# Second batch's inputs fetched as 32-token blocks and transposed on VectorE instead of TensorE

**Profiler page.** One profiled execution on the slowest core, in us unless ns is written; L12 is line 12 of the kernel. 1 busy time (PEld: TensorE's weight loads), 2 busy tenths in 40 slices (PEclk: granted clock), 3 DMA queues, 4 the chain that ended last, 5 costly groups with the idle time before them and its releaser, 6 DMA issues. The chain is left out here.

```text
span 1055.1 us, 13880 instructions
## 1 busy us (share of the span) xinstructions
PE 1039.8 (99%) x4921; PEld 867.1 (82%) x4921; DVE 784.4 (74%) x1364; ACT 532.1 (50%) x971; POOL 7.6 (1%) x18
## 2 busy tenths in 40 slices
PE   8999999999999999999999999999999999999997
PEld 7889878888888778888889887888888887888886
DVE  5436966776588898787766796777757889887798
ACT  4425874444255443433575387554435544334357
POOL 0000000000000000000000000000000000000001
PEclk9999999999999999999999999999999999999999
DMA  5700121110133232210854222312004322423152
GB/s 162 279 1 20 60 81 40 54 67 21 60 135 125 101 130 111 99 61 12 315 153 121 80 80 80 120 41 74 27 21 160 140 80 100 148 100 113 40 160 80
DMA packets 59326, 101.61 MB, mean 96 GB/s; under 512 B 3102, under 2 KB 38010, under 8 KB 55418
## 3 DMA queue, kind: packets, MB, share of 16 engines
q1 hardware_dynamic: 59168, 100.70, 27.9%
q10 hardware_dynamic: 90, 0.02, 0.0%
HBM read 79.74 MB, written 20.97 MB: 95 GB/s over the span
## 5 line engine op out<-in xcount | busy, mean ns | idle before, releaser
L220 PE MATMUL bank<-hid_hi,w_lo 128*128 128x512 f32 x512 | 201.1, 393 | 3.6 <-DVE acc L1138 2.6
L679 ACT ACTIVATE sbc<-sbc,bias 128x512 f32<-128x512 f32 x112 | 80.9, 725 | 240.0 <-DVE sbc L1113 175.2
L222 PE MATMUL bank<-hid_lo,w_hi 128*128 128x512 f32 x512 | 199.4, 389 | 0.0
L221 PE MATMUL bank<-hid_hi,w_hi 128*128 128x512 f32 x512 | 199.3, 389 | 0.0
L1138 DVE TENSOR_TENSOR acc<-bank,acc 128x512 f32<-128x512 f32 x224 | 153.8, 687 | 54.4 <-PE bank L222 54.2
L220 PE MATMUL bank<-ta_hi,w_lo 128*128 128x512 f32 x448 | 174.8, 390 | 0.0
L222 PE MATMUL bank<-ta_lo,w_hi 128*128 128x512 f32 x448 | 174.4, 389 | 0.0
L221 PE MATMUL bank<-ta_hi,w_hi 128*128 128x512 f32 x448 | 174.3, 389 | 0.0
L1113 DVE TENSOR_TENSOR sbc<-bank,sbc 128x512 f32<-128x512 f32 x144 | 98.1, 686 | 38.8 <-PE bank L222 38.6
L588 ACT ACTIVATE sbc<-bank 128x512 f32<-128x512 f32 x112 | 66.4, 595 | 112.6 <-PE bank L222 112.4
L1032 DVE TENSOR_TENSOR w_lo<-w_raw,w_hi 128x256 fp32r<-128x256 f32 (+1 forms) x176 | 93.7, 562 | 36.6 <-ACT w_hi L588 36.6
(11 more groups left out here) (225 smaller groups left out, 1548.5 us busy)
## 6 DMA issues: line engine op xcount, KB each, us to landing
w_raw<-in_L_cond_mW SPq DMA_DIRECT2D x48, 512.0 KB, 3.5
w_raw<-in_L_cond_cW SPq DMA_DIRECT2D x32, 512.0 KB, 4.4
pre_d<-sbc SPq DMA_DIRECT2D x10, 1024.0 KB, 3.9
sbc<-pre_d SPq DMA_DIRECT2D x10, 1024.0 KB, 7.3
x_raw<-in_x SPq DMA_DIRECT2D x4, 1024.0 KB, 5.6
e_raw<-in_L_cond_W_down SPq DMA_DIRECT2D x8, 512.0 KB, 5.4
e_raw<-in_L_cond_W_up SPq DMA_DIRECT2D x8, 512.0 KB, 4.4
out<-acc SPq DMA_DIRECT2D x16, 256.0 KB, 2.1
```

The lines of the kernel that those rows point to most:

```text
L220: nc.tensor.matmul(dst, w_l, a_h, start=start, stop=False, **kw)
L221: nc.tensor.matmul(dst, w_h, a_h, start=False, stop=False, **kw)
L222: return nc.tensor.matmul(dst, w_h, a_l, start=False, stop=stop, **kw)
L679: nc.scalar.activation(dst, dst, ACT.Gelu, **kw).then_inc(g_done[key], 1)
```

**Timings so far.**

| what | before |
|---|---|
| median of three runs | 1058.02 us |
| profiled execution: its own time, its span | 1056.88 us, 1055.1 us |
| mean granted TensorE clock | 0.998 of full |
| TensorE busy | 1039.8 us, 99% |
| VectorE busy | 784.4 us, 74% |
| ScalarE busy | 532.1 us, 50% |
| DMA queue of SyncE: packets, MB, share of 16 engines | 59168, 100.70, 27.9% |
| TensorE's waits for VectorE's adds into acc | 2.6 us in 6 waits |

**Reference program.**

```python
# x: (8, 256, 512), H = 2048
q, k, v = x @ Wq, x @ Wk, x @ Wv
attn = softmax(einsum('btd,bTd->btT', q, k) * V ** -0.5)
attn_out = einsum('btT,bTd->btd', attn, v) @ Wp + bp
cms_out = gelu(attn_out @ cW1 + cb1) @ cW2 + cb2 + one_hot(codes)[:, None, :]
modifier = gelu(concat([attn_out, cms_out], -1) @ mW1 + mb1) @ mW2 + mb2
x = clip(x + cms_out + modifier, 0.0, 1.0)
h = gelu(einsum('bsh,bhk->bsk', x, W_down[e]) + b_down[e][:, None, :])      # e = expert of each sequence
h = x + einsum('bsk,bkh->bsh', h, W_up[e]) + b_up[e][:, None, :]
out = layernorm(h) * ln_w[e][:, None, :] + ln_b[e][:, None, :]
```

**Patch.** The inputs of pairs 2 and 3 no longer pass through `x_raw` and TensorE. SyncE loads each of them during phase 2 of batch 0 (in iterations 18 and 21) into the 8 KB per partition of `x_blk`, in 16 DMAs. Each moves, for one group q of 32 partitions and one feature tile k, runs of 32 features (128 bytes) of every token, so that 32x32 blocks lie where VectorE's block transpose turns them into the feature-major tile. VectorE transposes one tile of 512 columns at each of eight points, two in each of the iterations 19, 20, 22 and 23, from `x_blk` to `xf`. ScalarE and VectorE then make the high and low parts from `xf` in SBUF; pair 3's are made ahead of attention. The copies into `xs` go, the stores to `xt_d` come from `xf` in iterations 21 and 24, and the waits that stood on `tr_mm` and `xf_done` stand on what frees the same banks now. In iteration 18 VectorE's first-part subtraction of w1 and the eviction `down(3)` change places with their neighbours.

```diff
-        xs = at("xs", W1H + 16 * KB, [P, 2, KT, TB])
+        x_blk = at("x_blk", X0 + 48 * KB, [P, KT * TB])
...
             if b:
-                for h in range(2):
-                    pe_down(pe, n - 2, (h,))
-                    pe_tr(pe, n + 1, (2 * h, 2 * h + 1))
+                pe_down(pe, n - 2)
...
-                    if it == QB + 1 and b + 1 < NBAT and step == 1:
-                        pe_tr(pe, 2 * b + 2)
...
-        def act_x_hi(act, n, tiles=range(4)):
-            for k in (3, 0, 1, 2) if n == 2 else tiles:
-                act.wait_ge(tr_mm[k], n + 1)
-                if n == 2 and k == 3:
-                    act.wait_ge(l2_mm, 8 * (RB - 1))
-                act_copy(x_hi[:, n % 2, k, :], ps[TR_BANK[n] + k][:, :]).then_inc(x_h[k], 1)
+        def act_x_hi(act, n):
+            if n >= 2:
+                act.wait_ge(xf_done, 4 * n + 4)
+                act.wait_ge(l2_mm, 8 * (RB - 3 + n))
+            for k in range(KT):
+                if n < 2:
+                    act.wait_ge(tr_mm[k], n + 1)
+                act_copy(x_hi[:, n % 2, k, :], xf[:, n % 2, k, :] if n >= 2 else ps[TR_BANK[n] + k][:, :]).then_inc(x_h[k], 1)
...
+        def dve_x_lo(dve, n, tiles=range(4)):
+            for k in tiles:
                 dve.wait_ge(x_h[k], n + 1)
-                sub(x_lo[:, n % 2, k, :], ps[TR_BANK[n] + k][:, :], x_hi[:, n % 2, k, :]).then_inc(x_l, 1)
+                src = xf[:, n % 2, k, :] if n >= 2 else ps[TR_BANK[n] + k][:, :]
+                sub(x_lo[:, n % 2, k, :], src, x_hi[:, n % 2, k, :]).then_inc(x_l, 1)
+
+        def dve_x_blocks(dve, n, k):
+            dve.wait_ge(x_in, 32 + 256 * (n - 1))
+            dve.wait_ge(resid_done, 2)
+            nc.vector.transpose(xf[:, n % 2, k, :], x_blk[:, k * TB:(k + 1) * TB]).then_inc(xf_done, 1)
...
+                blocks = {3: (2, 0), 4: (2, 2), 6: (3, 0), 7: (3, 2)}.get(it - 2 * NQ) if b + 1 < NBAT else None
...
-                down(3)
+                if not first_down:
+                    down(3)
+                if turn:
+                    dve_x_lo(dve, 2 * b + 2, (2,))
+                if blocks:
+                    dve_x_blocks(dve, blocks[0], blocks[1])
...
                 down(6)
+                if blocks:
+                    dve_x_blocks(dve, blocks[0], blocks[1] + 1)
...
+        def load_x_blocks(sp, n):
+            rows = x_rows[n * TB:(n + 1) * TB, :].rearrange("(c t) (k f) -> t k c f", t=32, k=KT)
+            for q in range(4):
+                for k in range(KT):
+                    sp.dma_start(x_blk[32 * q:32 * q + 32, k * TB:(k + 1) * TB].rearrange("p (c f) -> p c f", f=32),
+                                 rows[:, k, :, 32 * q:32 * q + 32]).then_inc(x_in, 16)
...
+                if b + 1 < NBAT and it in (2 * NQ + 2, 2 * NQ + 5):
+                    c = (it - 2 * NQ - 2) // 3
+                    sp.wait_ge(p3_mm, QB * b + 2 * NQ)
+                    if c:
+                        sp.wait_ge(xf_done, 12)
+                        sp.dma_start(xt_d[0, :, :], xf[:, 0, :, :].rearrange("p k n -> p (k n)")).then_inc(xd_out, 16)
+                    load_x_blocks(sp, 2 * b + 2 + c)
+                if b + 1 < NBAT and it == 2 * NQ + 8:
+                    sp.wait_ge(xf_done, 16)
+                    sp.dma_start(xt_d[1, :, :], xf[:, 1, :, :].rearrange("p k n -> p (k n)")).then_inc(xd_out, 16)
```

More of the change, by code:

```diff
@@ L291, in pe_tr @@
                         pe.wait_ge(bias_ready, 3)
[L292 to L295, removed]
                 else:
@@ L308, in pe_y @@
             elif n == 3:
-                pe.wait_ge(xf_done, 12)
+                pe.wait_ge(c12_done, QB)
             for k in range(KT):
@@ L434, in pe_down @@
                 if n == 0:
-                    pe.wait_ge(xf_done, 12)
+                    pe.wait_ge((c21_done, c11_done)[m], QB)
                 elif n == 1:
@@ L458, in pe_up @@
                 if n == 0:
-                    pe.wait_ge(xf_done, 12 + t + 1)
+                    pe.wait_ge(y_l, 8 + t + 1)
                 elif n == 1:
@@ L606, in act_w1_first @@
                     act.wait_ge(p3_mm, QB * b)
-                    act.wait_ge(xd_out, 32 * b)
                 act_copy(w1_hi[i % 2][:, 0, :, :], a11).then_inc(w1_h1, 1)
@@ L726, in act_x @@
             act_x_copy(act, n)
-        def act_x_hi(act, n, tiles=range(4)):
-            for k in (3, 0, 1, 2) if n == 2 else tiles:
-                act.wait_ge(tr_mm[k], n + 1)
-                if n == 2 and k == 3:
-                    act.wait_ge(l2_mm, 8 * (RB - 1))
-                act_copy(x_hi[:, n % 2, k, :], ps[TR_BANK[n] + k][:, :]).then_inc(x_h[k], 1)
+        def act_x_hi(act, n):
[6 more added lines that the diff above has]
+                act_copy(x_hi[:, n % 2, k, :], xf[:, n % 2, k, :] if n >= 2 else ps[TR_BANK[n] + k][:, :]).then_inc(x_h[k], 1)
         def act_x_copy(act, n):
-            for c, k in enumerate((3, 0, 1, 2) if n == 2 else range(KT)):
-                act.wait_ge(x_l, 4 * n + c + 1)
-                act_copy((xs if n >= 2 else xf)[:, n % 2, k, :], ps[TR_BANK[n] + k][:, :]).then_inc(xf_done, 1)
+            for k in range(KT):
+                act.wait_ge(x_l, 4 * n + k + 1)
+                act_copy(xf[:, n % 2, k, :], ps[TR_BANK[n] + k][:, :]).then_inc(xf_done, 1)
         def act_tiles(act, landed, n0, bank0, dst, done, tiles=range(4)):
@@ L777, in act_expert_piece @@
                 if part:
-                    act.wait_ge(resid_done, 2)
+                    act.wait_ge(x_l, 16)
+                    act.wait_ge(xd_out, 32)
                 else:
@@ L932, in act_attention @@
                                                  tiles)
-            if b == 0:
+            if b:
                 act_x_hi(act, n)
[L935 to L939, removed]
                 act_xp(act, n - 2)
@@ L943, in act_attention @@
                 act_up_bias(act, n - 2)
+                act_x_hi(act, n + 1)
+            else:
+                act_x_hi(act, n)
+                act_tiles(act, fold_mm, KT, 4, lambda k: aw_hi[1][:, k * V:(k + 1) * V], fold_hi, (KT - 1,))
+                act_x_copy(act, n)
             act_y(act, n)
             if b:
[L946 to L949, removed]
+                act_down(act, n - 2)
             else:
@@ L1150, in dve_t_sum @@
                         dve.wait_ge(ao_done[e], 2 * b + 2)
-                    dve.wait_ge(tr_mm[KT - 1], 2 * b + 2)
+                    dve.wait_ge(tr_mm[KT - 1], 2)
             elif name == "T2":
@@ L1187, in dve_clip @@
                 nc.vector.tensor_scalar(dst, dst, 0.0, 1.0, ALU.max, ALU.min).then_inc(clip_done, 1)
-        def dve_x_lo(dve, n, half=None):
-            order = (3, 0, 1, 2) if n == 2 else range(KT)
-            for k in order if half is None else order[2 * half:2 * half + 2]:
+        def dve_x_lo(dve, n, tiles=range(4)):
+            for k in tiles:
                 dve.wait_ge(x_h[k], n + 1)
-                sub(x_lo[:, n % 2, k, :], ps[TR_BANK[n] + k][:, :], x_hi[:, n % 2, k, :]).then_inc(x_l, 1)
+                src = xf[:, n % 2, k, :] if n >= 2 else ps[TR_BANK[n] + k][:, :]
[4 more added lines that the diff above has]
+            nc.vector.transpose(xf[:, n % 2, k, :], x_blk[:, k * TB:(k + 1) * TB]).then_inc(xf_done, 1)
         def dve_softmax(dve, n):
@@ L1371, in dve_attention @@
                 dve_expert_piece(dve, b - 1, 1)
+                dve_x_lo(dve, n + 1)
             dve_y(dve, n)
             if b:
-                for h in range(2):
-                    dve_h3(dve, n - 2, (h,))
-                    dve_x_lo(dve, n + 1, h)
+                dve_h3(dve, n - 2)
             else:
@@ L1511, in dve_mlp @@
                 first_down = it == 2 * NQ + 2
+                turn = it == QB + 1 and b + 1 < NBAT
+                blocks = {3: (2, 0), 4: (2, 2), 6: (3, 0), 7: (3, 2)}.get(it - 2 * NQ) if b + 1 < NBAT else None
                 if first_down:
@@ L1528, in dve_mlp @@
                 late = pph == 1 or it == 1
-                if 0 < it < QB - 1 and not late:
-                    dve_w1_first(dve, b, it + 1, (0, 1) if first_down else (0, 1, 2))
                 if first_down:
                     down(2)
-                    dve_w1_first(dve, b, it + 1, (2,))
-                else:
+                if 0 < it < QB - 1 and not late:
+                    dve_w1_first(dve, b, it + 1)
+                if not first_down:
                     down(1)
+                if turn:
+                    dve_x_lo(dve, 2 * b + 2, (0,))
                 if old and it != 2:
@@ L1553, in dve_mlp @@
                     down(2)
+                if turn:
+                    dve_x_lo(dve, 2 * b + 2, (1,))
                 if it >= QB and b + 1 == NBAT:
@@ L1557, in dve_mlp @@
                     dve_s_pre(dve, b, it, 5)
+                if first_down:
+                    down(3)
                 if old and pph != 1:
                     dve_hid(dve, b, it - 1, "22")
-                down(3)
+                if not first_down:
+                    down(3)
```

(19 more changed lines are left out.)

**Predicted.** TensorE, busy for 99% of the span, was taken to bound the kernel: 1058 - 3 (transposes) + 14 (waits for the delayed load), less a few us for TensorE's slack, gives 1066 us, range 1052 to 1089.

**After the run.** The kernel needs nearly the same time, 0.32% less.

The changed kernel takes 1052.55 us (median of 8 runs, 1050.55 to 1055.26) against 1055.95 us for the kernel before in the same session: a ratio of 0.9968, 95% interval 0.9959 to 0.9977. That is 3.4 us less (2.4 to 4.3), small but clear of noise. One of the eight runs of the kernel before, at 1153.18 us, was slow and is left out of the ratio; the other seven lie between 1055.05 and 1058.02 us. Forecast were 1066 us and a loss.

A forecast was written before the change was run, and what follows sets the result against it.

The forecast's parts named there:

- the queue delay: Block loads ahead of pre_d's load into sbc: VectorE waits about 7 us each time, TensorE soon with it, 14 us.
- Removed transposes: 32 TensorE transposes of the second batch's inputs go away, all on the path: about 3.2 us less.
- an iteration of the MLP's third phase has no gap on TensorE: Third phase of a batch's MLP: an iteration lasts 20.4 us without a TensorE gap, while VectorE keeps some slack.
- Drain of the small pieces: Each 1 MB input's 8192 pieces of 128 bytes take about 14 us in the queue, between 2.8 and 22 us.
- TensorE follows VectorE's wait, with a little slack: At both partial-sum loads TensorE soon waits with VectorE, which empties its banks: 14 us, less a few for slack.
- the forecast mechanism: Small pieces queued ahead delay the load into sbc beyond its slack of 6.7 and 10.4 us; VectorE, then TensorE, wait.
- Eight VectorE transposes: Added at 0.68 us each, two per iteration, fitting VectorE's idle pieces in the third phase: 0 to 1 us in all.
- The side forecast as the strongest other way: Small pieces drain within the 6 us of their issue, nothing waits, only the removed transposes count: 1054 us.

**Why the prediction was wrong.**

The main cause of the measured 3.4 us gain: 32 TensorE transposes left the path of an engine that is busy for 99% of the time, which is worth 3.0 us by a run, and a reorder of VectorE's evictions took 1.4 us more away. Against that, the queue delay that was forecast to cost 14 us less "a few" cost 2.8 us in the profiled execution of the changed kernel, and 0.55 us in another execution with the same block loads. Costs below are taken from the start of the same matmul in two traces, since TensorE's listed gaps understate or hide short delays.

- **Removed transposes, forecast 3.2 us: right.** The groups hold TensorE for 1.66, 0.79 and 0.79 us, and with idle transposes put back at the same places the gain shrank from 0.32% to 0.04%, by 3.0 us. By matmul starts the transposes are 3.5 us, and 0.6 us of it is lost again in a wait for one of VectorE's subtractions behind them, which is there only while the transposes are gone.
- **Moved evictions: a term left out of the sum.** The forecast gave them no price, and held that an iteration of the MLP's third phase has no gap on TensorE. In the trace before, TensorE waits 0.24 and 0.86 us for evictions in iteration 18 of that phase, in each batch, 2.2 us in all. With only VectorE's order changed there these listed waits disappear, and the kernel takes 1.4 us less (0.5 to 2.3). The matmuls behind the border start 0.67 us earlier in each batch, 1.3 us in all, and not 2.2, since shorter delays take their place.
- **Drain of the small pieces, taken as 14 us between bounds of 2.8 and 22: the step that failed.** The first set's 16 issues took 10.63 us, and the partial-sum load behind them landed 16.8 us after the issue of the weight load ahead of the set (371.60 to VectorE's start at 388.39), against 8.2 us before (issued 1.1 us behind it, landed 7.1 us later). So it was pushed back by 8.6 us and not by 14. VectorE was ready for it 6.3 us after it would have landed without the set, so a wait of 2.31 us is left where 7 were forecast. The second time, behind the 1 MB store too, it was pushed back by some 12 us where 17 were forecast, and the wait was 1.84 us. The 14 us was a value from the middle of wide bounds, and since only the excess over the slack counts, an error of 5.4 us in it tripled the wait.
- **TensorE follows VectorE's wait, with a little slack: right.** Of 2.31 and 1.84 us TensorE lost 1.75 and 1.1 us, so 0.6 to 0.7 us were covered each time. With the load issued ahead of the pieces both waits and their delays vanish from the trace; the time was 1.4 us below the changed kernel's (0.9955 against 0.9968), which is within noise. With pieces of 64 bytes, twice as many in twice as many issues, the waits were 10.80 and 11.0 us, TensorE idled 9.35 and 9.44 us, and the kernel was 1.8% slower than before: the forecast mechanism, at twice the pieces.
- **Eight VectorE transposes, forecast 0.68 us each and 0 to 1 us in all: right.** They take 0.70 us, and with the load moved ahead no gap of TensorE stands behind any of them.

The sum of the trace's terms: -3.5 + 0.6 (transposes, and the wait behind them) - 1.4 (moved evictions) - 0.7 (two short delays gone near the end of batch 0's MLP) + 2.8 (waits for the load) = -2.2 us, against -3.4 us measured (-4.3 to -2.4). The trace is one execution, and the last term is the one seen to change between executions; at 0.55 us the sum would be about -4.5 us. For the kernel with the load issued first, where that term is absent, the sum is -5.0 us and the measured change -4.8. The side forecast as the strongest other way, 1054 us or some 4 us less because nothing waits, came near the measured change partly by luck: it had the transposes right, but lacked the 2.1 us of moved evictions and lost short delays, and the waits for the load about made up for them.

What stays open: the share of the moved evictions between 0.5 and 2.3 us; what the waits for the load cost in the median run; which part of the change removed the two short delays, as no run took it alone (they are there with only the evictions moved, and gone with the transposes put back); and what paces the small pieces, the issuing engine or the 16 DMA engines behind it. The issues have no fixed price: with the 1 MB partial-sum load ahead of them the first set's 16 took 12.81 us instead of 10.63.

**What to carry to other kernels.**

Where TensorE is busy 99% of the time, list its few remaining waits one by one with their places and compare each with the diff: a reorder that looks incidental may sit exactly on one. What closing it is worth is not the listed gap: look up the same matmul's start in both traces, behind the place (here 1.3 us for 2.2 us of gaps, and 2.8 us for 1.6). A load that gets company ahead of it in a queue costs only what exceeds its slack, so the price of a small piece must be known, not taken from the middle of wide bounds; or the urgent load is issued first, which here removed the waits. A change of data path that adds DMA time can be right on the edge: in the traces, two sets of 8192 pieces cost 0.55 to 2.8 us, two of 16384 cost 22.8 us.

**What the runs showed of the hardware that was not expected.**

The stretches in which nothing but block loads moved, pieces of 128 bytes in the changed kernel first and of 64 bytes below (DMA share and GB/s last):

```profile
378.00:380.00 2.00, 1.86 (x8) 1.22 (x7) 1.99 (x3) 1.08 (x2) 0.00 (x0) 1.00 0.74 116
380.00:382.00 2.00, 1.98 (x9) 1.32 (x9) 2.00 (x4) 0.00 (x0) 0.00 (x0) 1.00 0.80 124
382.00:384.00 2.00, 2.00 (x11) 1.65 (x10) 1.74 (x4) 1.80 (x4) 0.00 (x0) 1.00 0.80 125
...
380.00:390.00 10.00, 9.84 (x42) 7.53 (x41) 7.74 (x12) 5.58 (x11) 0.00 (x0) 1.00 0.66 63
```

122 GB/s over 128 bytes is 0.95 pieces per ns, 63 GB/s over 64 bytes is 0.98: the rate goes by the number of pieces (or of issues, each of 512 pieces in both kernels). The 16 engines are not full meanwhile. Their busy time for a piece is 0.78 * 16 / 0.95 = 13.1 ns at 128 bytes and 0.66 * 16 / 0.98 = 10.8 ns at 64. The Trainium skill ("DMA: Bandwidth & Descriptors", Why small descriptors are slow (HBM only)) describes a fixed cost of about 3 cycles per packet on top of one beat for every 32 bytes; an estimate from it is 5 cycles for 64 bytes over 7 for 128, a ratio of 0.71. The measured 0.82 agrees in direction, with a larger fixed share: 64 bytes more cost 2.3 ns, so an estimate of the fixed part is 10.8 - 2.3 = 8.5 ns of each piece.

The same 16 block loads held the queue for 10.63 us in one execution and for 9.61 us in another, and near the edge of the slack that difference moved TensorE's listed gaps from 1.6 us to 0.16 us, and its loss by matmul starts from 2.8 us to 0.55 us.
